# Cross-attention and sparse feed-forward: order of the loads and products where projection hands over to attention

## The chip, the cores and the metric

The kernel runs on one core of a Trainium2 chip, as one launch. The metric is device time in microseconds (us), the median of several executions. "us from the span's start" is the clock of all rows below; the span is the profiled part of one execution.

## The reference, cut to what matters

```python
# x, ctx: (32, 64, 512) float32
def attention(latents, context, Wq, Wk, Wv, Wo):      # 32 heads of 128, 4 key/value heads
    hidden = concatenate([context, latents], axis=1)  # 128 keys per sequence
    q = (latents @ Wq).reshape(b, 64, 4, 8, 128)
    k = (hidden @ Wk).reshape(b, 128, 4, 128)
    v = (hidden @ Wv).reshape(b, 128, 4, 128)
    attn = softmax(einsum('bqhgd,bkhd->bhgqk', q, k) / sqrt(128))
    out = einsum('bhgqk,bkhd->bqhgd', attn, v)
    return out.reshape(b, 64, 32 * 128) @ Wo
def feed_forward(x, c1, c2, w1, w2t):                 # 1792 hidden units in 56 blocks of 32
    blk = (x @ c1.T @ c2.T).reshape(tokens, 56, 32)
    idx = argmax(blk, -1) + arange(0, 1792, 32)       # one unit of each block is used
    h = relu(einsum('bkm,bm->bk', w1[idx], x))
    return einsum('bk,bkm->bm', h, w2t[idx])
x = x + attention(layernorm(x), ctx, Wq, Wk, Wv, Wo)
x = x + feed_forward(layernorm(x), c1, c2, w1, w2t)
```

## The kernel before, in words

Every engine has its own program, written out by hand, and the engines wait for each other by semaphores. All large products run as three passes of a split number: each operand is kept as a high part (a ScalarE copy in the reduced format) and a low part (the rest, a subtraction on VectorE or GpSimd). Three lines, L77 to L79, issue these passes wherever they occur.

**Projection.** There are 40 jobs; a job projects a pair of heads for two tiles of 512 tokens by seven half-size products (p1 to p7) instead of eight, with the sums of weights and of tokens that this needs. The weight sums (`weight_sums`, L413 to L428) run on GpSimd. The token sums (`token_sums`, L441 to L448, four subtractions of 128x1024) run on GpSimd too; `high_sums` (ScalarE) and `low_sums` (VectorE, L541) split them. There are four groups e of jobs; the first two make keys and values of the context, the last two keys, values and queries of x. TensorE runs p1 of job n, then p4 and p3 of job n-1, then p2, p6, p5 and p7 of job n. ScalarE copies a partial result at p1, p6 (`copy_u2`), p7 (`copy_u3`) and p4 (`copy_c21`), VectorE adds the others (L584). Before its `copy_u2` in group 0, ScalarE turns two pieces of the next group's context into high parts (L460), for which SyncE has to load them. Results go to DRAM (`store_job`) and come back later.

**Attention.** Sixteen steps u (token tile, key/value head), each of eight slots (one sequence each), k = 8u + j. A slot is scores, maximum (VectorE, L907), exponentials (ScalarE, L856), probabilities, transposes, and the product with the values (`times_v`). There is one bank for scores, so the scores of slot k+1 wait for the exponentials of slot k. The first step runs inside the last jobs. From slot 8 on, TensorE's loop body is: scores(k+1), `project_out` half 0, transposes(k), `project_out` half 1, `times_v`(k-1). `project_out` multiplies the finished step with a row block of Wo; it waits for the low part of the row (`wo_low`) and for the low part of the attention output (`o_low`, made by `low_o`, L899, after ScalarE's `high_o`, L847). ScalarE's body is: `high_o`(k-2), exponentials(k+1), `high_probT`(k), `high_wo`(k-6), then the rare extras: at slot 8 the two halves of step 1's values (L885), at slot 120 the feed-forward's c1 and a wait for its w1, at slots 121 to 123 w1, at slot 124 c2.

**Loads.** SyncE issues nearly all transfers in the order of its program, and a wait holds up all that stand behind it. For slot k it issues row k-6 of Wo (`load_wo`, L804), which waits until GpSimd has made the low part of the row two before (same buffer), and then that slot's other loads: queries (j = 0 to 3), keys and values (j = 4) of the next step, and at slot 120 (`load_feed_forward`, L162, L817 to L819) the first tile of the feed-forward, c1, w1 and c2.

**Hand-over to the feed-forward.** At slot 127, VectorE makes the low part of c2 in one instruction (L1296, 64x1792). At slot 128 it does statistics and normalisation of the first feed-forward tile, and the last `low_o` stands behind that.

Of the kernel before, what the change touches and what calls it, by code (L numbers as in the profile page):

```python
# [8 lines left out]
ALU = mybir.AluOpType  # L9
# [221 lines left out]
class Project:  # L231
# [205 lines left out]
    def token_sums(self, pool, e):  # L437
# [10 lines left out]
        nc.gpsimd.tensor_tensor(xf[:, self.B21], xf[:, self.B21], xf[:, self.B22], ALU.subtract).then_inc(self.t_sum, 1)  # L448

# [551 lines left out]
def project_and_attend(nc, shared, front, x, ctxT, w_pairs, wv, wo, c1, c2, w1, q_d, k_d, v_d, x1_d):  # L1001
    with ExitStack() as stack:
# [34 lines left out]
        def _(sp):  # L1037
# [8 lines left out]
            for e in GROUP_LIST:  # L1046
# [5 lines left out]
                for job in range(pr.FIRST_JOB[e], pr.FIRST_JOB[e] + pr.JOBS[e]):  # L1052
# [4 lines left out]
                    if e == 2 and job - pr.FIRST_JOB[2] in (0, 1):  # L1057
                        pr.load_x(sp, 2 + job - pr.FIRST_JOB[2])
                    if pending(job) is not None:
                        for tile in range(2):  # L1060
                            pr.store_job(sp, job - 1, tile)
# [13 lines left out]
                    if job == JOBS - 1:  # L1075
                        at.load_k(sp, 1)
                        at.load_v(sp, 1)
            for tile in range(2):
                pr.store_job(sp, JOBS - 1, tile)
            for k in range(TB, SLOTS + TB):  # L1080
                u, j = k // TB, k % TB
                at.load_wo(sp, k - TB + at.WO_AHEAD)
# [11 lines left out]
        def _(pool):  # L1094
            set_identity(nc, pool, shared.ident, shared.ident_set, shared.ident_done)
            pr.weight_sums(pool, 0)
            pr.token_sums(pool, 0)
            pr.weight_sums(pool, 1)
# [32 lines left out]
        def _(act):  # L1131
# [12 lines left out]
            for e in GROUP_LIST:  # L1144
# [14 lines left out]
                for job in range(pr.FIRST_JOB[e], pr.FIRST_JOB[e] + pr.JOBS[e]):  # L1159
# [19 lines left out]
                    if k is not None:  # L1179
                        at.high_o(act, k - 1)  # L1180
                        if k + 2 < TB:
                            at.exponentials(act, k + 2)
                        at.high_probT(act, k + 1)
                        at.high_wo(act, k - TB + at.WO_AHEAD)
                        at.high_wo(act, k + 1 - TB + at.WO_AHEAD)
                    if job == JOBS - 1:
                        at.exponentials(act, TB)
                    pr.copy_u3(act, job)
# [41 lines left out]
        def _(dve):  # L1230
# [3 lines left out]
            for i in range(4, 8):  # L1234
                pr.plain_low_dve(dve, i)
            for e in GROUP_LIST:
# [16 lines left out]
                for job in range(pr.FIRST_JOB[e], pr.FIRST_JOB[e] + pr.JOBS[e]):  # L1253
# [23 lines left out]
                    if job == 1 or at_job in (2, 4):  # L1277
                        pr.normalize(dve, 0 if job == 1 else 1 + at_job // 2)
                    if job == JOBS - 1:
                        at.maximum(dve, TB)  # L1280
                        at.probabilities(dve, TB)
                    pr.add_c22(dve, job)
# [4 lines left out]
            for k in range(TB, SLOTS + TB):  # L1287
# [6 lines left out]
                if u == at.DRAIN and j == HG - 1:  # L1294
                    dve.wait_ge(shared.c2_high, 1)
                    nc.vector.tensor_tensor(shared.c2_s[P // 2:P], at.c2_raw[P // 2:P], shared.c2_s[P // 2:P],  # L1296
                                            ALU.subtract).then_inc(shared.c2_low, 1)
# [16 lines left out]
        def _(pe):  # L1314
            pr.first_values(pe)
            for e in GROUP_LIST:
# [9 lines left out]
                for job in range(pr.FIRST_JOB[e], pr.FIRST_JOB[e] + pr.JOBS[e]):  # L1326
# [22 lines left out]
                    if job == JOBS - 1:  # L1349
                        at.scores(pe, TB)  # L1350
# [8 lines left out]
                    if job == MIXED - 1:  # L1359
                        at.scores(pe, 0)  # L1360
            for k in range(TB, SLOTS + TB):
# [459 lines left out]
```

## Time and profile before

| | |
|---|---|
| median of 3 runs | 1504.05 us (1501.86 to 1505.31) |
| the profiled execution | 1504.13 us, its span 1502.4 us |
| TensorE busy | 1469.1 us, 98% of the span |
| VectorE, ScalarE, GpSimd busy | 838.2, 765.6, 448.0 us |
| granted TensorE clock, mean | 0.997 of full speed |

How to read it: the engine that is busy 98% of the span is the one whose idle stretches can be won or lost; an idle stretch of another engine counts only where TensorE waits at its end. A timeline row gives start, duration, engine, line and operation, and in brackets the engine's idle time before the row with what released it.

### The profile page before, as it was taken

To read this page: it belongs to the slowest core of one execution; us is meant where nothing else is said; L and a number is where in the kernel's file an instruction comes from. 1 tells how busy PE (TensorE), PEld (TensorE's weight loads), DVE (VectorE), ACT (ScalarE), POOL (GpSimd) and SP (SyncE) were. 2 spreads that over 40 slices of the span, in tenths; PEclk is the share of its full clock that TensorE was granted. 3 is DMA by queue.
4 is the path that set the end of the run, shared out by engine and by line. 5 is a ranking of instruction groups with operands and counts; after the bars stand their busy time and mean duration, and the time that the engine had idled before them with its cause. 6 is when DMAs were issued, how large, how long until landed. Compare 5 with 4: busy or idle time off the path is not lost. (4 is left out here: it accounts for less than half of the span.)

```text
span 1502.4 us, 21949 instructions
## 1 busy us (share of the span) xinstructions
PE 1469.1 (98%) x7384; PEld 1215.0 (81%) x7384; DVE 838.2 (56%) x1567; ACT 765.6 (51%) x2010; POOL 448.0 (30%) x399
## 2 busy tenths in 40 slices
PE   7999999999999899999999999999989999999999
PEld 6778888888888688888888888888877787787876
DVE  6725543434457466666666666666646464564634
ACT  5454455344456366666666666666733422313222
POOL 5762345423341133333333333333425300000000
PEclk9999999999999999999999999999999999999999
DMA  7435444345643645444444554445314201020010
GB/s 254 152 119 204 168 154 154 148 147 196 216 163 113 206 134 166 141 141 163 160 134 140 168 168 132 134 166 169 136 44 168 77 29 56 1 84 1 28 43 29
DMA packets 88541, 195.55 MB, mean 130 GB/s; under 512 B 7664, under 2 KB 24048, under 8 KB 87152
## 3 DMA queue, kind: packets, MB, share of 16 engines
q1 hardware_dynamic: 87280, 188.90, 36.9%
q10 hardware_dynamic: 1152, 5.24, 0.9%
q8 instruction: 62, 1.02, 0.3%
q14 instruction: 47, 0.39, 0.1%
HBM read 135.40 MB, written 58.72 MB: 129 GB/s over the span
## 5 line engine op out<-in xcount | busy, mean ns | idle before, releaser
L828 POOL TENSOR_TENSOR at_wo_s<-at_wo_raw,at_wo_s 128x512 fp32r<-128x512 f32 x128 | 163.6, 1278 | 440.9 <-ACT at_wo_s L873 440.9
L856 ACT ACTIVATE at_e<-bank,at_negmax 128x128 f32<-128x128 f32 x512 | 180.9, 366 | 177.5 <-DVE at_negmax L907 177.4
L77 PE MATMUL bank<-at_wo_s,at_o 128*128 128x512 f32 x512 | 222.0, 434 | 5.6 <-DVE at_o L899 2.9
L79 PE MATMUL bank<-at_wo_s,at_o 128*128 128x512 f32 x512 | 202.4, 395 | 0.0
L78 PE MATMUL bank<-at_wo_s,at_o 128*128 128x512 f32 x512 | 200.9, 392 | 0.0
L584 DVE SCALAR_TENSOR_TENSOR pr_qo<-bank,pr_qo 128x512 f32<-128x512 f32 x120 | 82.6, 688 | 183.9 <-PE bank L79 103.7
L503 ACT ACTIVATE pr_qo<-bank 128x512 f32<-128x512 f32 x160 | 95.6, 598 | 174.4 <-PE bank L79 172.7
L77 PE MATMUL bank<-pr_odd,pr_wop 128*128 128x512 f32 x400 | 159.4, 399 | 2.4 <-ACT pr_qo L503 1.5
L79 PE MATMUL bank<-pr_odd,pr_wop 128*128 128x512 f32 x400 | 156.2, 391 | 0.0
L78 PE MATMUL bank<-pr_odd,pr_wop 128*128 128x512 f32 x400 | 156.1, 390 | 0.0
L953 PEld LDWEIGHTS bank<-at_k,at_q 128*128 128x128 f32 x1024 | 134.1, 192 | 17.5 <-issue 4.3
L953 PE MATMUL bank<-at_k,at_q 128*128 128x128 f32 x1024 | 136.1, 276 | 5.1 <-issue 3.9
L899 DVE TENSOR_TENSOR at_o<-bank,at_o 128x512 fp32r<-128x512 f32 x128 | 88.5, 691 | 89.5 <-ACT at_o L847 89.5
L920 DVE TENSOR_TENSOR at_prob<-at_e,at_inverse 128x256 f32<-128x256 f32 x256 | 109.4, 427 | 9.1 <-DVE at_inverse L918 0.4
L79 PEld LDWEIGHTS bank<-at_wo_s,at_o 128*128 128x128 f32 x512 | 96.3, 188 | 21.9
L77 PEld LDWEIGHTS bank<-at_wo_s,at_o 128*128 128x128 f32 x512 | 97.2, 190 | 18.2 <-issue 3.3
L918 DVE RECIPROCAL at_inverse<-at_total 128x2 f32<-128x2 f32 x256 | 42.4, 166 | 117.7 <-ACT at_e L856 117.2
L78 PEld LDWEIGHTS bank<-at_wo_s,at_o 128*128 128x128 f32 x512 | 97.5, 191 | 12.4
L856 ACT ACTIVATION_READ_ACCUMULATOR at_e<-bank,at_negmax 128x1 f32 x512 | 103.9, 203 | 0.0
L420 POOL TENSOR_TENSOR pr_wraw<-pr_wraw 128x256 f32<-128x256 f32 x40 | 34.6, 866 | 214.6 <-DMA pr_wraw<-w_pairs 214.6
L1589 ACT ACTIVATE ff_hidden<-ff_h 128x512 f32<-128x512 f32 x56 | 33.5, 598 | 122.5 <-PE ff_h L79 122.5
L1636 DVE SCALAR_TENSOR_TENSOR ff_hidden<-ff_m,ff_hidden 128x512 f32<-128x512 f32 x56 | 38.7, 691 | 99.5 <-PE ff_m L1709 99.5
(164 smaller groups left out, 3322.0 us busy)
## 6 DMA issues: line engine op xcount, KB each, us to landing
q_d<-pr_qo SPq DMA_DIRECT2D x64, 512.0 KB, 2.7
at_q<-q_d SPq DMA_DIRECT2D x64, 512.0 KB, 3.6
at_wo_raw<-wo SPq DMA_DIRECT2D x128, 256.0 KB, 2.6
pr_wraw<-w_pairs SPq DMA_DIRECT2D x40, 512.0 KB, 3.3
v_d<-pr_vo SPq DMA_DIRECT2D x32, 256.0 KB, 2.0
k_d<-pr_qo SPq DMA_DIRECT2D x16, 512.0 KB, 3.0
at_k<-k_d SPq DMA_DIRECT2D x16, 512.0 KB, 4.1
at_v_raw<-v_d SPq DMA_DIRECT2D x32, 256.0 KB, 5.2
```

What stands on the lines that cost most here:

```text
L77: nc.tensor.matmul(out, sh, mh, start=start, stop=False, skip_group_check=read_between)
L78: nc.tensor.matmul(out, sh, ml, start=False, stop=False, skip_group_check=read_between)
L79: return nc.tensor.matmul(out, sl, mh, start=False, stop=stop, skip_group_check=read_between)
L503: self.nc.scalar.activation(self.qo_part(job, head, tile), self.of_bank(job, self.bank_a(job)), ACT.Copy, scale=SCALE if self.is_key(job) ...
L584: self.nc.vector.scalar_tensor_tensor(part, of, SCALE if self.is_key(job) else 1.0, part, ALU.mult, ALU.add).then_inc(added, 1)
L828: self.nc.gpsimd.tensor_tensor(to[:, 1], self.wo_raw[:, number % 2], to[:, 0], ALU.subtract).then_inc(self.wo_low, 1)
L856: last = self.nc.scalar.activation(self.e[:, i], self.s_ps[:, i * KEYS:(i + 1) * KEYS], ACT.Exp, bias=self.negmax[:, i:i + 1], accum_out=s ...
L899: self.nc.vector.tensor_tensor(part[:, 1], self.o_ps[:].rearrange("p (h t) -> p h t", h=HG), part[:, 0], ALU.subtract).then_inc(self.o_low, 1)
L918: self.nc.vector.reciprocal(self.inverse[:, rows], self.total[:, rows]).then_inc(self.inverse_done, 1)
L920: self.nc.vector.tensor_tensor(self.prob[:, rows], self.e[:, rows], self.inverse[:, rows].unsqueeze(2).to_broadcast([P, 2, KEYS]), ALU.mul ...
L953: last = self.nc.tensor.matmul(self.s_ps[:, i * KEYS:(i + 1) * KEYS].rearrange("p (k t) -> p k t", k=2), self.q[u % 2][:, i, j], self.k[u ...
L1636: nc.vector.scalar_tensor_tensor(hidden[:, i], m_ps[1][:], 0.0, hidden[:, i], ALU.max, ALU.mult).then_inc(used_done, 1)
```

## The change

Four things are done. (1) At the last job, SyncE loads step 1's keys, row 2 of Wo and step 1's values ahead of the stores of the job before, not behind them; from slot 8 on, each slot loads one row of Wo further, so all loads of a slot stand one row later in SyncE's program. (2) The scores of slot 8 are issued behind p7 of the last job, not behind p6; ScalarE and VectorE finish that job's last copy and addition before they turn to slot 8. (3) The first group's token sums are made on VectorE, ahead of the first weights' low parts, and leave GpSimd. (4) The low part of c2 is made in four quarters, at slots 125 to 128.

```diff
+    def first_token_sums(self, dve, which):
+        nc, xf = self.nc, self.xf
+        dve.wait_ge(self.first_low, 8)
+        wait(dve, self.t_sum, which)
+        out, a, b = [(self.B11, self.B12, self.B11), (self.B12, self.B22, self.B12),
+                     (self.B22, self.B22, self.B11), (self.B21, self.B21, self.B22)][which]
+        nc.vector.tensor_tensor(xf[:, out], xf[:, a], xf[:, b], ALU.subtract).then_inc(self.t_sum, 1)
...
@@ SyncE, in the loop over jobs
+                    if job == JOBS - 1:
+                        at.load_k(sp, 1)
+                        at.load_wo(sp, 2)
+                        at.load_v(sp, 1)
                     if pending(job) is not None:
                         for tile in range(2):
                             pr.store_job(sp, job - 1, tile)
...
-                    if job == JOBS - 1:
-                        at.load_k(sp, 1)
-                        at.load_v(sp, 1)
...
-                at.load_wo(sp, k - TB + at.WO_AHEAD)
+                at.load_wo(sp, k - TB + at.WO_AHEAD + 1)
                 if u == at.DRAIN and j == 0:
                     at.load_feed_forward(sp)
@@ GpSimd
-            pr.weight_sums(pool, 0)
-            pr.token_sums(pool, 0)
-            pr.weight_sums(pool, 1)
+            for job in range(2):
+                pr.weight_sums(pool, job)
@@ ScalarE
+                    pr.copy_u3(act, job)
                     if job == JOBS - 1:
                         at.exponentials(act, TB)
-                    pr.copy_u3(act, job)
@@ VectorE
+            for which in range(4):
+                pr.first_token_sums(dve, which)
...
+                    pr.add_c22(dve, job)
                     if job == JOBS - 1:
                         at.maximum(dve, TB)
                         at.probabilities(dve, TB)
-                    pr.add_c22(dve, job)
...
-                if u == at.DRAIN and j == HG - 1:
+                if u == at.DRAIN and j >= TB - 3:
                     dve.wait_ge(shared.c2_high, 1)
-                    nc.vector.tensor_tensor(shared.c2_s[P // 2:P], at.c2_raw[P // 2:P], shared.c2_s[P // 2:P],
-                                            ALU.subtract).then_inc(shared.c2_low, 1)
+                    part = slice((j - TB + 3) * INTER // 4, (j - TB + 4) * INTER // 4)
+                    nc.vector.tensor_tensor(shared.c2_s[P // 2:P, part], at.c2_raw[P // 2:P, part],
+                                            shared.c2_s[P // 2:P, part], ALU.subtract).then_inc(shared.c2_low, 1)
+                if u == at.DRAIN + 1 and j == 0:
+                    part = slice(3 * INTER // 4, INTER)
...
@@ TensorE
                     pr.p6(pe, job)
...
-                    if job == JOBS - 1:
-                        at.scores(pe, TB)
                     pr.p5(pe, job)
...
                     if job == MIXED - 1:
                         at.scores(pe, 0)
+                    if job == JOBS - 1:
+                        at.scores(pe, TB)
```

SyncE's transfers where the last jobs end: `q_d` are stores of a job, `at_k`, `at_v_raw`, `at_q` loads for attention, `at_wo_raw` rows of Wo. Before:

```order
95 L403 DMA q_d<-pr_qo 128x1024 x2
96 L775 DMA at_q_83<-q_d 128x1024 x4
97 L403 DMA q_d<-pr_qo 128x1024 x2
98 L784 DMA at_k_85<-k_d 128x2x512
99 L795 DMA at_v_raw_89<-v_d 64x8x128 x2
100 L403 DMA q_d<-pr_qo 128x1024 x2
101 L804 DMA at_wo_raw<-wo 128x512
```

The same place now:

```order
95 L403 DMA q_d<-pr_qo 128x1024 x2
96 L784 DMA at_q_83<-q_d 128x1024 x4
97 L793 DMA at_k_85<-k_d 128x2x512
98 L813 DMA at_wo_raw<-wo 128x512
99 L804 DMA at_v_raw_89<-v_d 64x8x128 x2
100 L403 DMA q_d<-pr_qo 128x1024 x4
101 L813 DMA at_wo_raw<-wo 128x512
```

The keys, a row of Wo and the values stand ahead of two stores, and the row behind the last stores is one number higher.

SyncE's transfers at slot 120: `fr_x`, `at_c_raw` (c1, later c2) and `at_w_raw` (w1) are the feed-forward's. Before:

```order
262 L811 DMA at_x_97<-x 128x4x512
263 L804 DMA at_wo_raw<-wo 128x512 x2
264 L162 DMA fr_x<-x_d 128x2048
265 L817 DMA at_c_raw<-c 128x512
266 L818 DMA at_w_raw<-w 128x1536
267 L819 DMA at_c_raw<-c 128x1792
268 L804 DMA at_wo_raw<-wo 128x512 x13
```

The same place now:

```order
262 L820 DMA at_x_97<-x 128x4x512
263 L813 DMA at_wo_raw<-wo 128x512 x2
264 L162 DMA fr_x<-x_d 128x2048
265 L826 DMA at_c_raw<-c 128x512
266 L827 DMA at_w_raw<-w 128x1536
267 L828 DMA at_c_raw<-c 128x1792
268 L813 DMA at_wo_raw<-wo 128x512 x12
```

The order reads alike, but only 12 rows of Wo are left behind the group where 13 were: it stands behind the load of row 115, not of row 114.

TensorE at the end of the last job: `at_k,at_q` are scores (128x128), L77 to L79 with `pr_wop` the products. Before:

```order
2093 L79 MATMUL bank<-pr_odd,pr_wop 128x512
2094 L953 MATMUL bank<-at_k_85,at_q_83 128x128 x4
2095 L77 MATMUL bank<-pr_odd,pr_wop 128x512
...
2106 L79 MATMUL bank<-pr_odd,pr_wop 128x512
2107 L953 MATMUL bank<-at_k_85,at_q_83 128x128 x4
2108 L77 MATMUL bank<-pr_odd,pr_wop 128x512
```

The same place now:

```order
2104 L78 MATMUL bank<-pr_odd,pr_wop 128x512
2105 L79 MATMUL bank<-pr_odd,pr_wop 128x512
2106 L962 MATMUL bank<-at_k_85,at_q_83 128x128 x8
2107 L77 MATMUL bank<-pr_odd,pr_wop 128x512
2108 L78 MATMUL bank<-pr_odd,pr_wop 128x512
```

The scores of slots 8 and 9 were twelve matmuls (p5 and p7) apart and now follow each other directly.

## Rows read from the trace of the kernel before

**Rows 1.** The page's busy times: TensorE, share of the span, instructions.

```profile
PE 1469.1 (98%) x7384; PEld 1215.0 (81%) x7384; DVE 838.2 (56%) x1567; ACT 765.6 (51%) x2010; POOL 448.0 (30%) x399
```

**Rows 2.** Timeline of TensorE, rows after an idle stretch: start, duration, [idle, releaser].

```profile
34.41 0.50 PE L77 MATMUL bank<-pr_odd,pr_wop 128*128 128x512 f32 x1 [0.88 <-DVE pr_odd L541]
38.96 0.47 PE L77 MATMUL bank<-pr_odd,pr_wop 128*128 128x512 f32 x1 [1.49 <-ACT pr_qo L503]
56.31 0.47 PE L77 MATMUL bank<-pr_even,pr_wop 128*128 128x512 f32 x1 [1.76 <-DVE pr_qo L584]
...
505.93 1.99 PE L953 MATMUL bank<-at_k,at_q 128*128 128x128 f32 x8 [3.86 <-issue]
524.43 0.47 PE L77 MATMUL bank<-at_wo_s,at_o 128*128 128x512 f32 x1 [2.64 <-POOL at_wo_s L828]
...
1103.85 0.76 PE L77 MATMUL bank<-at_wo_s,at_o 128*128 128x512 f32 x1 [2.91 <-DVE at_o L899]
```

**Rows 3.** VectorE and ScalarE timelines, and loads of context pieces, near the start.

```profile
27.57 6.78 DVE L541 TENSOR_TENSOR pr_odd<-pr_xf,pr_odd 128x1024 fp32r<-128x1024 f32 x3
73.17 1.23 DVE L541 TENSOR_TENSOR pr_odd<-pr_xf,pr_odd 128x1024 fp32r<-128x1024 f32 x1 [1.49 <-ACT pr_odd L478]
...
37.20 1.13 ACT L460 ACTIVATE pr_odd<-pr_xf 128x512 fp32r<-128x512 f32 x2
...
L373 SPq DMA_DIRECT2D pr_xf<-ctxT x2: 376/377/378, 32.4 to 32.9; - x2
...
DMA to landing us min/median/max: 4.3/4.4/4.5
```

**Rows 4.** Timeline of SyncE's queue at the last job; landing times of the keys' loads.

```profile
500.55 0.44 SPq L784 DMA_DIRECT2D at_k<-k_d  x1
...
DMA to landing us min/median/max: 4.4/4.5/5.3
```

**Rows 5.** Timelines of VectorE, ScalarE and TensorE, slots 8 and 9.

```profile
507.96 0.69 DVE L907 TENSOR_REDUCE at_negmax<-bank 128x4 f32<-128x512 f32 x1 [6.45 <-PE bank L953]
512.06 0.69 DVE L584 SCALAR_TENSOR_TENSOR pr_qo<-bank,pr_qo 128x512 f32<-128x512 f32 x1 [1.22 <-ACT pr_qo L503]
...
509.73 0.37 ACT L856 ACTIVATE at_e<-bank,at_negmax 128x128 f32<-128x128 f32 x1
...
511.01 0.39 PE L79 MATMUL bank<-pr_odd,pr_wop 128*128 128x512 f32 x1
511.23 1.05 PE L953 MATMUL bank<-at_k,at_q 128*128 128x128 f32 x8
```

**Rows 6.** Timelines of ScalarE and VectorE, slots 8 to 10.

```profile
521.45 0.63 ACT L873 ACTIVATE at_wo_s<-at_wo_raw 128x512 fp32r<-128x512 f32 x1 [2.25 <-DMA at_wo_raw<-wo]
...
523.63 0.69 DVE L899 TENSOR_TENSOR at_o<-bank,at_o 128x512 fp32r<-128x512 f32 x1 [3.66 <-ACT at_o L847]
```

**Rows 7.** SyncE and ScalarE near slot 120, w1's landing time; slowest loads (DMA view).

```profile
1047.49 5.12 SPq L804 DMA_DIRECT2D at_wo_raw<-wo  x2
...
1053.60 0.43 SPq L818 DMA_DIRECT2D at_w_raw<-w  x1
...
1057.16 55.50 SPq L804 DMA_DIRECT2D at_wo_raw<-wo  x13
...
1061.04 0.61 ACT L847 ACTIVATE at_o<-bank 128x512 fp32r<-128x512 f32 x1
...
DMA to landing us min/median/max: 6.6/6.6/6.6
...
pr_x_in<-x SPq DMA_DIRECT2D x2, 1024.0 KB, 13.4
```

**Rows 8.** Timelines of VectorE and ScalarE, slots 127 and 128.

```profile
1093.37 3.02 DVE L1296 TENSOR_TENSOR sh_c_s<-at_c_raw,sh_c_s 64x1792 fp32r<-64x1792 f32 x1
...
1097.03 2.46 DVE L168 BATCH_NORM_STATS2 fr_stats<-fr_x 128x6 f32<-128x512 f32 x4
...
1094.09 0.60 ACT L847 ACTIVATE at_o<-bank 128x512 fp32r<-128x512 f32 x1 [0.96 <-PE bank L79]
```

More of the change, by code:

```diff
@@ L1293, in _ @@
                 at.low_probT(dve, k)
-                if u == at.DRAIN and j == HG - 1:
+                if u == at.DRAIN and j >= TB - 3:
                     dve.wait_ge(shared.c2_high, 1)
-                    nc.vector.tensor_tensor(shared.c2_s[P // 2:P], at.c2_raw[P // 2:P], shared.c2_s[P // 2:P],
-                                            ALU.subtract).then_inc(shared.c2_low, 1)
+                    part = slice((j - TB + 3) * INTER // 4, (j - TB + 4) * INTER // 4)
[3 more added lines that the diff above has]
+                    part = slice(3 * INTER // 4, INTER)
+                    nc.vector.tensor_tensor(shared.c2_s[P // 2:P, part], at.c2_raw[P // 2:P, part],
+                                            shared.c2_s[P // 2:P, part], ALU.subtract).then_inc(shared.c2_low, 1)
                 if u == at.DRAIN + 1:
```

## The prediction

> **What bounds the kernel now.** First the page's busy times: TensorE works 1469.1 us of a span of 1502.4 [rows 1], so 33.3 us of idle stretches, and stretches at the low clock, are all that a change of order can win. Then TensorE's timeline, for the rows behind an idle stretch and what released them. Three such places are touched: the first jobs (0.88, 1.49 and 1.76 us), the first slots of attention after the last job (3.86 and 2.64), and the end of attention (2.91) [rows 2]. Then, for each place, the timelines of the engines that were waited for, followed back to the transfer or instruction that came last [rows 3 to 8].
>
> **First token sums on VectorE.** GpSimd loses four sums of 128x1024, VectorE gets them, one behind the other. The trace has no such sum on VectorE; the nearest rows are its low parts of the same shape, 1.23 us alone and 6.78/3 = 2.26 each beside GpSimd [rows 3]. Four cost 4.9 to 9.0 us; I take about 7, since GpSimd's weight sums run beside them. They stand ahead of the first weights' low parts, on which p1 waits, so the whole VectorE chain behind them moves later by about what the shorter sharing with GpSimd gives back. The low parts of the sums were the 0.88 us that p6 waited for; three of them ended at 34.35 (27.57 + 6.78) and should now end about 32, ahead of p6's 33.5. But p7 of the same job waits for ScalarE's copy behind p6, which stands behind two context pieces (37.20, 1.13 us). Their loads were issued at 32.4 and 32.9 and landed 4.3 to 4.5 us later, at 36.7 and 37.35 [rows 3], behind SyncE's stores, which do not move. So the copy starts at 37.35 + 0.57 = 37.9 in place of 38.3, and p7 at 38.6 in place of 38.96: of 0.88 + 1.49 us, 0.4 comes out, and the rest stays as one longer wait. Bounds: the sums take as long as the worst low parts and p6 comes 1.6 us later (loss of 1.6), or the copy is free and the 1.76 at 56.31 goes as well (gain of 4.1). I take 0.4.
>
> **Scores of slot 8 behind p7, keys ahead of the stores.** TensorE was free for these scores at 505.93 - 3.86 = 502.07 and the keys were not there: issued at 500.55, landed 5.3 us later [rows 4]. The load waits for p3 of the job before; that stands twelve matmuls ahead of p6's end, and twelve take 2.72 us at the 0.22 to 0.23 us from one to the next [rows 5], so it can be issued at 499.4 and, at 4.5 to 5.3 us, lands at 503.9 to 504.7. TensorE now does p5 and p7 first, to 502.07 + 2.72 = 504.8, when the keys are there. The 3.86 us go. What is late next is the scores of slot 9, now directly behind, which wait for slot 8's exponentials, and ahead of these VectorE now does the last addition (L584). From p7's end (511.01 + 0.39 = 511.40) to that addition it took 0.66, the addition 0.69 [rows 5]: 504.8 + 1.35 = 506.15. From the start of the maximum to the end of the exponentials it took 509.73 + 0.37 - 507.96 = 2.14: 508.3. The scores of slot 9 started at 511.23, now at 508.35: 2.9 us gained, with a new idle stretch of about 508.35 - 505.85 = 2.5. Bounds: 1.1 (the new stretch costs the clock, below, and keys land at the late end) and 3.9 (no new wait beyond half the chain). Queued behind these scores are p4 and p3 of the last job and all of slot 8, which move with them; behind the two loads and the keys' wait on SyncE stand two stores, for which nobody waits before the loads of much later steps.
>
> **Row 2 of Wo ahead of the stores.** At slot 8 ScalarE stood 2.25 us for this row [rows 6], then had the values' high parts and `high_o` to do; `low_o` at 523.63 + 0.69 = 524.32 released TensorE at 524.43, although GpSimd is named there [rows 2, 6]. Loaded at 500, the row is there. TensorE's 2.64 shrink by 2.25: 2.3 with the values' low parts, that move along. Bounds 1.5 and 2.6.
>
> **Low part of c2 in quarters.** 3.02 us for the whole [rows 8], so 0.76 a quarter (estimate). Quarters one and two run in slots 125 and 126, where VectorE waits for ScalarE anyway; three and four stay on the chain to the last `low_o`. Without the whole, `low_o` of slot 126 waits for ScalarE's copy (1094.09 + 0.60 = 1094.7), takes its 0.6, then the fourth quarter, and the statistics start at 1096.05 in place of 1097.03 [rows 8]. TensorE's last wait here was for the `low_o` behind them, so it ends 1.0 earlier, while the idle stretch grows by the gain ahead of it and the low clock behind it lasts a little longer: 0.8. Bounds 0 (quarters one and two delay a slot by as much) and 1.8.
>
> **Loads one row later: the cost.** Each load of a slot stands behind the next row of Wo, whose load waits for GpSimd's low part, one per slot. Keys and values, issued at j = 4, are first used by ScalarE at j = 6: two slots less the delay still leave more than they take to land. Slot 120 has no such margin, since its loads are used in the same slot. Row 114 was issued at the end of the pair that ran to 1047.49 + 5.12 = 1052.61, w1 0.99 later at 1053.60, and it landed 6.6 us after, at 1060.2; ScalarE passed its wait for w1 and did `high_o` at 1061.04 without idling [rows 7]. Row 115 was issued at 1057.16. Behind it w1 is issued at about 1057.16 + 0.4 + 0.99 = 1058.55 and lands at 1065.15. ScalarE then stands for 4.1 us with `high_o`, the exponentials and the rows of Wo queued behind it. From there to slot 126 ScalarE and VectorE run without a pause but for each other, and at its end TensorE already waits for the exponentials; nothing absorbs the delay, so TensorE gets the 4.1 us, as idle pieces of under 2 us each. Bounds: 3.0 and 5.2 if w1 lands 1.1 us earlier or later.
>
> **Sum.** The profiled execution is 1504.13, 0.08 above the median of the runs, so its own time serves: 1504.13 - 0.4 - 2.9 - 2.3 - 0.8 + 4.1 = 1501.8 us. GpSimd's, ScalarE's and the remaining moves are covered by TensorE's work.
>
> **Rivals.** (a) The new idle stretch at slot 9 costs the clock. The row after 2.64 us idle ran at full length (0.47), the one after 2.91 us at the low level (0.76) [rows 2]; 2.5, if it comes out a few tenths longer, lies between. Price: from 505.93 to 511.23 it took 5.30 for what takes 1.05 + 2.72 = 3.77 at the high level [rows 2, 5], so 1.5 us: 1503.3. Against it: the chain has to be 0.2 us longer than the rows say. The Trainium skill (TensorE: Matmul & The Clock Gate, Part 1: The HAM clock gate) says that one kernel was measured with 6, 11 or 14 slow matmuls, depending on where it fell; by it this stretch may keep the clock in one execution and lose it in the next, and the sum would lie between 1501.8 and 1503.3. The rows here, one of each kind, neither show nor exclude that. (b) The feed-forward loads are hidden: the row's wait on SyncE passes earlier than I think, or w1 lands within its old slack. Then the 4.1 do not come: 1497.7. For it: only one execution shows these loads; against: the row numbers in SyncE's order and the 55.50 us of issues that follow GpSimd slot by slot. (c) The start gives all it could: GpSimd, 11 us lighter, also no longer slows the normalisation ahead of the wait at 56.31, and 1.76 more go: 1500.0. Against: that wait moves with the products before it. (d) On the other side: slot 120's loads land late. They start with 1 MB and 256 KB ahead of w1; the two 1 MB loads of x at the start took 13.4 us [rows 7]. Landing after 13.4, w1 arrives at 1072.0, ScalarE stands 10.9 us, and the time is 1501.8 + 6.8 = 1508.6. It decides against the change from a landing of 9 us (the gains of 6.4 are then used up), and shows beyond noise from 12. Against: the same four loads, with the same row of Wo ahead, took 6.6, and nothing new is in the queue.
>
> **How the numbers follow.** Less than 0.2% (3.0 us) can't be told from no change here. Chances: the forecast 0.40 (own range 1500.2 to 1503.4), (a) 0.25, (b) 0.14, (c) 0.11, (d) 0.10. Faster by over 0.2% means below 1501.0: all of (b), most of (c) and a quarter of the forecast, 0.35. Slower means above 1507.1: (d), 0.09. The rest, 0.56, is no change. The range reaches from within (b) to 1506.0, which leaves out most of (d) and the last part of (b): 1497.2 to 1506.0.
>
> **What would show it.** Right: the 3.86 gone, a wait of about 2.5 ended by ScalarE's exponentials before slot 9's scores; 2.64 down to under 0.6; p7 of the first job at 38.4 to 38.8; ScalarE idle about 4 us at slot 120 ended by the load of w1, and TensorE idle in pieces near 1065 to 1085 that sum to 4 more than before; the statistics about 1 us earlier against their slot. Wrong: no ScalarE wait for w1 (then b), a slow first matmul behind the new wait (a), p6 of the first job still waiting, or w1 landing after more than 9 us (d).

## The result, and the profile after

The changed kernel takes 1515.26 us (median of 6 runs, 1512.79 to 1519.10), the kernel before 1504.94 (6 runs, 1501.86 to 1509.68). The ratio is 1.0070, its 95% interval 1.0044 to 1.0097: about 10.5 us slower, above the forecast range. The profiled execution took 1514.83, its span 1513.1, 10.7 more than before [rows 1].

First the page's busy times of the changed kernel, to be held against [rows 1]:

```profile
PE 1471.6 (97%) x7364; PEld 1216.9 (80%) x7384; DVE 848.2 (56%) x1574; ACT 765.3 (51%) x2010; POOL 434.3 (29%) x395
```

TensorE is busy 2.5 us longer, with matmuls at the low clock, and idle 8.2 us longer. TensorE's timeline shows where; its rows answer to [rows 2] (start, duration, engine, line, operation, [idle before, releaser]; the lines of most helpers stand 9 further down):

```profile
39.54 0.77 PE L77 MATMUL bank<-pr_odd,pr_wop 128*128 128x512 f32 x1 [3.01 <-ACT pr_qo L512]
63.64 0.77 PE L77 MATMUL bank<-pr_even,pr_wop 128*128 128x512 f32 x1 [7.13 <-DVE pr_qo L593]
92.56 0.63 PE L641 MATMUL bank<-sh_ident,pr_x_in 128*128 128x128 f32 x4 [1.18 <-ACT pr_xf L474]
...
518.56 1.16 PE L962 MATMUL bank<-at_k,at_q 128*128 128x128 f32 x8 [2.65 <-ACT at_e L865]
529.36 0.47 PE L77 MATMUL bank<-at_wo_s,at_o 128*128 128x512 f32 x1 [0.29 <-issue]
...
988.79 1.16 PE L962 MATMUL bank<-at_k,at_q 128*128 128x128 f32 x8 [0.29 <-ACT at_e L865]
...
1071.53 0.47 PE L77 MATMUL bank<-at_wo_s,at_o 128*128 128x512 f32 x1 [3.11 <-DVE at_o L908]
1094.12 1.16 PE L962 MATMUL bank<-at_k,at_q 128*128 128x128 f32 x8 [0.88 <-ACT at_e L865]
...
1114.29 0.76 PE L77 MATMUL bank<-at_wo_s,at_o 128*128 128x512 f32 x1 [4.68 <-DVE at_o L908]
```

The same pieces of work in the trace before, from which the losses can be summed:

```profile
82.34 0.63 PE L632 MATMUL bank<-sh_ident,pr_x_in 128*128 128x128 f32 x4 [1.18 <-ACT pr_xf L465]
...
983.86 1.16 PE L953 MATMUL bank<-at_k,at_q 128*128 128x128 f32 x8 [0.28 <-ACT at_e L856]
...
1085.11 1.16 PE L953 MATMUL bank<-at_k,at_q 128*128 128x128 f32 x8 [0.40 <-ACT at_e L856]
```

How late the changed kernel is at each, and what each stretch adds:

| up to | before | after | late by | this stretch | forecast |
|---|---|---|---|---|---|
| first transposes of x (the start) | 82.34 | 92.56 | 10.22 | +10.2 | -0.4 |
| scores of slot 9 | 511.23 | 518.56 | 7.33 | -2.9 | -2.9 |
| product with row 2 of Wo | 524.43 | 529.36 | 4.93 | -2.4 | -2.3 |
| scores of slot 127 (slot 120's loads) | 1085.11 | 1094.12 | 9.01 | +4.1 | +4.1 |
| last product held up by `low_o` (c2) | 1103.85 | 1114.29 | 10.44 | +1.4 | -0.8 |

Three terms came out as forecast to 0.1. The start took 10.2 us where 0.4 were to be won, and c2 changed sign. VectorE's, GpSimd's and ScalarE's timelines at the start:

```profile
15.57 6.71 DVE L457 TENSOR_TENSOR pr_xf<-pr_xf 128x1024 f32<-128x1024 f32 x4
...
38.28 0.63 ACT L469 ACTIVATE pr_odd<-pr_xf 128x512 fp32r<-128x512 f32 x1 [0.35 <-DMA pr_xf<-ctxT]
38.82 0.58 ACT L512 ACTIVATE pr_qo<-bank 128x512 f32<-128x512 f32 x1
...
49.73 5.40 POOL L434 TENSOR_TENSOR pr_odd<-pr_xf,pr_odd 128x512 fp32r<-128x512 f32 x4 [2.04 <-ACT pr_odd L469]
...
52.69 1.22 DVE L91 SCALAR_TENSOR_TENSOR pr_rstd<-pr_step,pr_guess 128x4 f32<-128x4 f32 x1
53.94 8.95 DVE L572 TENSOR_SCALAR pr_x_in<-pr_x_in,pr_meanvar,pr_rstd 128x512 f32<-128x512 f32 x4
55.08 2.56 POOL L441 TENSOR_TENSOR pr_xf<-pr_xf 128x1024 f32<-128x1024 f32 x1
57.79 2.34 POOL L444 TENSOR_TENSOR pr_xf<-pr_xf 128x1024 f32<-128x1024 f32 x1
...
62.81 0.68 DVE L593 SCALAR_TENSOR_TENSOR pr_qo<-bank,pr_qo 128x512 f32<-128x512 f32 x1
```

The sums themselves cost VectorE 6.7 us, the 7 of the forecast, and the wait of p6 is gone. What was not foreseen stands further down. The four normalising instructions (L572) take 8.95 us. GpSimd makes the second group's token sums beside them, and three of the four VectorE instructions take about as long as one such sum (2.56 to 2.59 us). The addition for p3 of job 1 (L593) stands behind them on VectorE, and TensorE waits 7.13 us for it. The same pieces in the trace before, where the normalisation takes 5.14 us and is over before the sums begin:

```profile
50.43 5.14 DVE L563 TENSOR_SCALAR pr_x_in<-pr_x_in,pr_meanvar,pr_rstd 128x512 f32<-128x512 f32 x4
55.49 0.68 DVE L584 SCALAR_TENSOR_TENSOR pr_qo<-bank,pr_qo 128x512 f32<-128x512 f32 x1
56.65 2.40 POOL L441 TENSOR_TENSOR pr_xf<-pr_xf 128x1024 f32<-128x1024 f32 x1
```

The windows of the profile show what follows in the changed kernel (stretch, its length, busy time of PE, PEld, DVE, ACT, POOL, then the granted clock):

```profile
60.00:70.00 10.00, 6.36 (x15) 5.03 (x16) 6.80 (x13) 0.00 (x0) 4.95 (x3) 0.51 0.01 2
```

A granted clock of 0.51 is the lower of the two levels, so the next fourteen matmuls start 0.43 us apart and not 0.22: another 2.9 us by the transposes. Slot 120 on ScalarE and the quarters of c2 on VectorE, to be held against [rows 7, 8]:

```profile
1068.18 0.63 ACT L1221 ACTIVATE sh_c_s<-at_c_raw 128x512 fp32r<-128x512 f32 x1 [2.61 <-DMA at_c_raw<-c]
1070.06 0.60 ACT L856 ACTIVATE at_o<-bank 128x512 fp32r<-128x512 f32 x1 [1.25 <-DMA at_w_raw<-w]
...
1095.15 1.29 POOL L837 TENSOR_TENSOR at_wo_s<-at_wo_raw,at_wo_s 128x512 fp32r<-128x512 f32 x1 [4.64 <-ACT at_wo_s L882]
1095.36 1.56 DVE L1308 TENSOR_TENSOR sh_c_s<-at_c_raw,sh_c_s 64x448 fp32r<-64x448 f32 x1
...
1102.99 1.29 POOL L837 TENSOR_TENSOR at_wo_s<-at_wo_raw,at_wo_s 128x512 fp32r<-128x512 f32 x1 [0.84 <-ACT at_wo_s L882]
1103.98 0.78 DVE L1308 TENSOR_TENSOR sh_c_s<-at_c_raw,sh_c_s 64x448 fp32r<-64x448 f32 x1
```

ScalarE stood 2.61 + 1.25 = 3.9 us for c1 and w1, as forecast 4.1. The quarters took 1.56, 1.55, 0.78 and 1.61 us, and each ended 0.48 or 0.49 us after a low part of a row of Wo on GpSimd (1095.15 + 1.29 = 1096.44, and 1095.36 + 1.56 = 1096.92; 1104.28 and 1104.76 for the third). So 0.48 is a quarter's own length, and the rest is a wait for GpSimd, paid four times.

### The profile page after: what moved, and what is told of

Its sections match the earlier page's. It is cut to its first block and busy times, and to the rows that moved or that the text cites. A ratio compares the mean times of both kernels' runs of the same rounds, so it can differ in the third digit from the quotient of the medians.

```text
span 1513.1 us, 21934 instructions
## 1 busy us (share of the span) xinstructions
PE 1471.6 (97%) x7364; PEld 1216.9 (80%) x7384; DVE 848.2 (56%) x1574; ACT 765.3 (51%) x2010; POOL 434.3 (29%) x395
## 5 line engine op out<-in xcount | busy, mean ns | idle before, releaser
L77 PE MATMUL bank<-at_wo_s,at_o 128*128 128x512 f32 x512 | 222.1, 434 | 8.1 <-DVE at_o L908 7.8
L79 PE MATMUL bank<-at_wo_s,at_o 128*128 128x512 f32 x512 | 202.4, 395 | 0.0
L593 DVE SCALAR_TENSOR_TENSOR pr_qo<-bank,pr_qo 128x512 f32<-128x512 f32 x120 | 82.6, 688 | 189.4 <-PE bank L79 107.0
L77 PE MATMUL bank<-pr_odd,pr_wop 128*128 128x512 f32 x400 | 159.2, 398 | 3.1 <-ACT pr_qo L512 3.0
L79 PE MATMUL bank<-pr_odd,pr_wop 128*128 128x512 f32 x400 | 156.5, 391 | 0.0
L79 PEld LDWEIGHTS bank<-at_wo_s,at_o 128*128 128x128 f32 x512 | 96.4, 188 | 21.9
L77 PEld LDWEIGHTS bank<-at_wo_s,at_o 128*128 128x128 f32 x512 | 97.2, 190 | 21.0 <-issue 8.9
L78 PEld LDWEIGHTS bank<-at_wo_s,at_o 128*128 128x128 f32 x512 | 97.6, 191 | 12.4
L420 POOL TENSOR_TENSOR pr_wraw<-pr_wraw 128x256 f32<-128x256 f32 x40 | 31.3, 783 | 224.0 <-DMA pr_wraw<-w_pairs 224.0
```

Of the source, the lines that this page charges most:

```text
L77: nc.tensor.matmul(out, sh, mh, start=start, stop=False, skip_group_check=read_between)
L78: nc.tensor.matmul(out, sh, ml, start=False, stop=False, skip_group_check=read_between)
L79: return nc.tensor.matmul(out, sl, mh, start=False, stop=stop, skip_group_check=read_between)
L593: self.nc.vector.scalar_tensor_tensor(part, of, SCALE if self.is_key(job) else 1.0, part, ALU.mult, ALU.add).then_inc(added, 1)
```

## The experiments

Two theories for the start. *Meeting*: GpSimd, freed of the first sums, makes its second sums earlier, VectorE's normalisation is later, they meet, and the addition for p3 stands behind. *Direct cost*: the 6.7 us on VectorE push the whole start. A third possibility was that the loss is not made at the start at all. This table gives the start of each kernel's profiled execution; the text refers to its rows.

| kernel | wait before p7 | normalisation starts, takes | second sums start | p3 of job 1 starts (wait) | transposes |
|---|---|---|---|---|---|
| before | 1.49 | 50.43, 5.14 | 56.65 | 56.31 (1.76) | 82.34 |
| changed | 3.01 | 53.94, 8.95 | 55.08 | 63.64 (7.13) | 92.56 |
| sums alone | 2.43 | 48.57, 5.76 | 54.00 | 55.07 (1.56) | 81.08 |
| sums back | 1.73 | 50.47, 5.13 | 56.69 | 56.35 (1.56) | 82.38 |
| addition first | 2.66 | 56.01, 8.29 | 53.56 | no wait | 82.53 |
| second sums held | 3.36 | 51.73, 3.82 | 55.63 | 56.30 (1.53) | 82.32 |
| copy first | under 0.3 | 48.34, 5.13 | 54.55 | 54.21 (1.59) | 80.20 |
| loads alone | 2.68 | 53.68, 7.87 | 56.27 | 62.30 (5.47) | 90.94 |
| four repairs | under 0.3 | 54.73, 10.19 | 54.64 | no wait | 84.76 |
| repairs, sums held | under 0.3 | 53.95, 1.92 | 55.94 | no wait | 78.59 |

Medians are each beside the kernel before on the same chip.

**Sums alone** (the kernel before and the new function on VectorE only).

> The kernel before with one part of the change, the first token sums on VectorE. Theory (collision): GpSimd, freed of these sums, makes the second group's sums during VectorE's normalisation, each normalising instruction takes about 2.2 us in place of 1.3, and p3 of job 1 waits for the addition behind them: a wait of about 7 us there, low clock after it, the transposes near 82 us late by about 10, time 1504.9 + 10.2 = 1515.1. Rival (elsewhere): most of the 10.5 us come from the hand-over to attention and from slot 120, and what the start loses is absorbed before the last job: 1505 to 1507.

1514.29 us (8 runs, 1502.70 to 1515.38) against 1504.36, ratio 1.0061 [1.0039, 1.0082]. So this part alone costs what the whole change costs. Its runs fall apart, and the profiled one was the shortest, at 1502.70:

```profile
48.57 5.76 DVE L573 TENSOR_SCALAR pr_x_in<-pr_x_in,pr_meanvar,pr_rstd 128x512 f32<-128x512 f32 x4
54.00 2.56 POOL L441 TENSOR_TENSOR pr_xf<-pr_xf 128x1024 f32<-128x1024 f32 x1
54.25 0.68 DVE L594 SCALAR_TENSOR_TENSOR pr_qo<-bank,pr_qo 128x512 f32<-128x512 f32 x1
55.07 0.47 PE L77 MATMUL bank<-pr_even,pr_wop 128*128 128x512 f32 x1 [1.56 <-DVE pr_qo L594]
```

Here VectorE does all the extra work and the normalisation is over as the second sums begin: 1.2 us better than before at p3. That speaks against the direct cost, though by one execution; the seven longer runs, 1510.21 and above, were not profiled.

**Sums back** (the changed kernel with the first token sums on GpSimd).

```diff
-            for job in range(2):
-                pr.weight_sums(pool, job)
+            pr.weight_sums(pool, 0)
+            pr.token_sums(pool, 0)
+            pr.weight_sums(pool, 1)
```

> The changed kernel with the first token sums back on GpSimd. Theory: the start is that of before (p3 of job 1 waits under 2 us), and what is left is -2.9 (scores of slot 8) - 2.4 (row 2 of Wo) + 4.1 (slot 120) + 1.4 (c2 in quarters) = +0.2 against before: 1505.1. Rival (elsewhere): the start's loss is not what the time is made of, and this stays at 1512 or more.

1507.53 us (12 runs; eight from 1504.96 to 1508.73, four from 1515.02 to 1519.81) against 1504.36, ratio 1.0030 [1.0007, 1.0054]. The start is that of before, as expected; 2.4 more than expected remain. The profiled run shows low clock behind slot 9's wait (12.38 us from there to the product with row 2 of Wo, in the changed kernel 10.80) and slot 120's (first product 0.76, there 0.47). The four longest runs were not profiled; whether they are meetings is open.

**Addition first.**

```diff
+                    if job == 1:
+                        pr.add_c22(dve, job)
                     if job == 1 or at_job in (2, 4):
                         pr.normalize(dve, 0 if job == 1 else 1 + at_job // 2)
-                    pr.add_c22(dve, job)
+                    if job != 1:
+                        pr.add_c22(dve, job)
```

> The changed kernel, with job 1's addition for p3 put ahead of the normalisation on VectorE; the sums stay on VectorE and GpSimd still meets the normalisation. Theory (the normalisation as a cover over the addition): the normalisation is as slow as now (7 to 9 us), but p3 does not wait for it: it starts at about 56.5 in place of 63.6 and the clock is kept, another 2.9 us: 1515.3 - 10.0 = 1505.3. Rival (direct cost): the sums' 6.7 us on VectorE have delayed the whole chain, the wait only turns up at another place (a transpose or a value), and the time stays above 1513.

1506.64 us (12 runs, 1506.03 to 1509.59), ratio 1.0016 [1.0000, 1.0032]. The normalisation still met the sums and took 8.29 us, yet 8.6 us were back, and no run was above 1509.59. A smaller wait is left further on: 2.44 us at 68.77, for ScalarE's copy of the values. The large loss needs both the meeting and the addition queued behind it.

**Second sums held** (GpSimd waits for the four normalising instructions).

```diff
                     if 7 in (*pieces_of(job)[0], *pieces_of(job)[1]):
+                        if e == 0:
+                            pool.wait_ge(pr.norm_done, TC)
                         pr.token_sums(pool, e + 1)
```

> The changed kernel, with GpSimd's second group of token sums held back until the four normalising instructions of the first tile are done; the order on VectorE is that of the change. Theory (collision with these sums): the normalising instructions take 1.3 us beside the plain low parts and about 0.5 alone, in place of 2.2; p3 of job 1 starts at 57.5 in place of 63.6 with about 1 us of wait, the clock is kept there, and the time is 1515.3 - 6.1 - 2.9 = 1506.3. Rival (VectorE is simply late, or GpSimd's work of any kind slows it as much): the normalisation still takes over 7 us and the time is above 1512.

1507.60 us (12 runs, 1506.28 to 1509.01), against 1503.70, ratio 1.0015 [0.9998, 1.0031].

```profile
51.73 3.82 DVE L572 TENSOR_SCALAR pr_x_in<-pr_x_in,pr_meanvar,pr_rstd 128x512 f32<-128x512 f32 x4
55.48 0.68 DVE L593 SCALAR_TENSOR_TENSOR pr_qo<-bank,pr_qo 128x512 f32<-128x512 f32 x1
55.63 2.38 POOL L441 TENSOR_TENSOR pr_xf<-pr_xf 128x1024 f32<-128x1024 f32 x1 [1.28 <-DVE pr_x_in L572]
```

VectorE's program is that of the changed kernel, word for word; only GpSimd's sums are held, and the 7 us went. In this execution the normalisation also began 2.2 us earlier than in the changed kernel's (51.73 for 53.94), which is not the hold's doing; so the meeting is shown by all twelve runs, none above 1509.01, where the changed kernel has none below 1512.79. TensorE had no wait for the held sums.

**Copy first** (ScalarE's copy behind p6 of job 0 ahead of the two context pieces, for which it waits 2.46 + 0.35 us in the changed kernel).

```diff
+                    if job == 0:
+                        pr.copy_u2(act, job)
                     for i in pieces_of(job)[0]:
                         piece(e + 1, i)
...
-                    pr.copy_u2(act, job)
+                    if job > 0:
+                        pr.copy_u2(act, job)
```

> The changed kernel, with ScalarE's copy behind p6 of job 0 put ahead of the two context pieces; nothing else differs, so VectorE and GpSimd keep the order of the change. Theory (the trigger is the wait of p7): p7's 3.0 us shrink to about 1.2, the clock is kept behind it, normalisation starts near 49 and is over before GpSimd's sums begin, as in the one execution of the sums alone that took 1502.7; p3 starts near 55: 1515.3 - 8.6 - 2.9 = 1503.8. Rival (the collision needs no late trigger, GpSimd's earlier sums are enough): the 7 us wait of p3 stays and the time is above 1512.

1504.64 us (12 runs, eleven from 1502.25 to 1505.36, one 1514.38), ratio 0.9996 [0.9975, 1.0017]. Again nothing on VectorE or GpSimd was changed. p7 starts at 35.75, straight behind p5, and its wait of 3.01 gives way to one of 1.13 at 39.76; the normalisation is over before the sums begin:

```profile
48.34 5.13 DVE L572 TENSOR_SCALAR pr_x_in<-pr_x_in,pr_meanvar,pr_rstd 128x512 f32<-128x512 f32 x4
54.55 2.40 POOL L441 TENSOR_TENSOR pr_xf<-pr_xf 128x1024 f32<-128x1024 f32 x1
```

So in the changed kernel's order a late p7 sets the meeting off. The one run of 1514.38 was not profiled, so that nothing else can set it off is not shown. How: after a late p7 the four small instructions of the inverse root fall beside GpSimd's plain low parts, and three of them take 1.04 to 1.22 us each, in the trace before 0.16 to 0.66, so the normalisation starts 3.5 us late where p7 was 0.6 late and lost the clock.

**Slot 120's loads ahead of their row of Wo again.**

```diff
-                at.load_wo(sp, k - TB + at.WO_AHEAD + 1)
                 if u == at.DRAIN and j == 0:
                     at.load_feed_forward(sp)
+                at.load_wo(sp, k - TB + at.WO_AHEAD + 1)
```

> The changed kernel, with the feed-forward's loads at slot 120 put back ahead of that slot's row of Wo on SyncE, as they stood before. Theory: ScalarE's waits of 2.61 and 1.25 us for c1 and w1 go, and TensorE's 3.11 and 0.88 us with them: 1515.3 - 4.1 = 1511.2. Rival: these waits stand in for another limit (ScalarE and VectorE at the start of the last step), and the time falls by less than 1.

1512.57 us (6 runs) against 1504.36, ratio 1.0054 [1.0033, 1.0076]. The start still has its wait, here 7.29 us. From the scores at 989.20 to those at 1090.50 it takes 101.30 us, in the changed kernel 1094.12 - 988.79 = 105.33, before 101.25: 4.0 back.

**c2 in one instruction** (with the addition first).

> The changed kernel, with c2's low part in one instruction again, and with job 1's addition ahead of the normalisation, so that the start does not blur it (that base alone: 1506.6). Theory: the quarters cost 1.4 us, because each waits beside GpSimd's low part of a row of Wo; from the scores with 0.88 us of wait near 1086 to the products near 1106 it takes 18.7 us as before, in place of 20.2, and the time is 1505.2. Rival (the quarters save the 0.8 of the forecast and the 1.4 belong to the late loads of slot 120): the stretch takes over 20.2 and the time is 1507.4.

1503.30 us (12 runs, 1502.85 to 1506.40), ratio 0.9988 [0.9969, 1.0007]; 3.3 less than the addition first alone.

```profile
508.31 2.08 PE L962 MATMUL bank<-at_k,at_q 128*128 128x128 f32 x8 [2.66 <-ACT at_e L865]
520.61 0.47 PE L77 MATMUL bank<-at_wo_s,at_o 128*128 128x512 f32 x1 [0.30 <-issue]
...
1085.57 1.16 PE L962 MATMUL bank<-at_k,at_q 128*128 128x128 f32 x8 [0.89 <-ACT at_e L865]
...
1104.32 0.47 PE L77 MATMUL bank<-at_wo_s,at_o 128*128 128x512 f32 x1 [1.31 <-DVE at_o L908]
```

1104.32 - 1085.57 = 18.75 us in place of 20.17: the 1.4 are the quarters'. The last wait shrinks from 4.68 to 1.31. A part of that is the clock and not c2: the clock fell ahead of this wait here (matmuls 0.43 us apart from 1098.84 on), where in the trace before it fell behind a wait of 2.91 [rows 2]. From the wait to the end of the span it then took 1.7 us less than with the addition first alone.

**Scores alone** and **loads alone** (each half of the hand-over on the kernel before; slot 120's loads in their old place).

> The kernel before with one part of the change, the scores of slot 8 behind p7; the loads stay where they were. Theory (keys and scores are one gain, bounded by the keys' landing): the keys land at about 505.9 as before, so the scores still wait about 1 us behind p7, slot 9's scores start 1.8 earlier than before, and the 2.64 us for row 2 of Wo stay: 1503.7 - 1.8 = 1501.9. Rival (the order of the products alone gives the gain): the full 2.9.

> The kernel before with one part of the change, the loads of step 1's keys, of row 2 of Wo and of step 1's values ahead of the stores (and a row of Wo more in each slot, with the feed-forward's loads in their old place); scores stay behind p6. Theory: the wait of 3.86 us shrinks to about 2.2, and the wait of 2.64 us to 0.3: 1503.7 - 1.7 - 2.4 = 1499.6. Rival (the loads land no earlier, since they meet the loads of queries and weights): both waits stay within 0.5 us and the time is 1503.

Scores alone: 1504.00 us against 1503.80, ratio 1.0011 [0.9991, 1.0031]. Loads alone: 1497.46 us (12 runs; eight from 1493.90 to 1497.95, four from 1505.22 to 1506.43), ratio 0.9953 [0.9929, 0.9976]. Both missed, in opposite directions. From the first transposes to the scores at 983.86 before, it took 901.52 us; with the scores alone 0.6 less, with the loads alone 6.4 less, with both 5.3 less. With the scores alone two waits stand in place of the 3.86: 1.28 us for the keys and 2.32 for slot 8's exponentials, with the low clock behind them. The profiled run of the loads alone is one of the four:

```profile
39.65 0.47 PE L77 MATMUL bank<-pr_odd,pr_wop 128*128 128x512 f32 x1 [2.68 <-ACT pr_qo L512]
...
53.68 7.87 DVE L572 TENSOR_SCALAR pr_x_in<-pr_x_in,pr_meanvar,pr_rstd 128x512 f32<-128x512 f32 x4
56.27 2.52 POOL L441 TENSOR_TENSOR pr_xf<-pr_xf 128x1024 f32<-128x1024 f32 x1
...
62.30 0.77 PE L77 MATMUL bank<-pr_even,pr_wop 128*128 128x512 f32 x1 [5.47 <-DVE pr_qo L593]
...
512.09 1.13 PE L962 MATMUL bank<-at_k,at_q 128*128 128x128 f32 x8 [1.44 <-issue]
```

Two things are to be seen. The meeting occurs here too, although this kernel has its token sums on GpSimd as before: p7 came late, here behind 3.49 us in which ScalarE stood for a weight sum of GpSimd, and a wait of 5.47 us at p3 followed. And the scores of slot 8, behind p6, wait only 1.44 us for their keys.

**Four repairs** (addition first, copy first, slot 120's loads, c2 whole).

> The changed kernel with four repairs: job 1's addition ahead of the normalisation, job 0's copy behind p6 ahead of the two context pieces, the feed-forward's loads ahead of slot 120's row of Wo, c2's low part in one instruction. Theory (the four losses are separate and each repair takes away its own): the start is 0.9 + 0.5 + 1.7 better than before, scores and Wo give 2.9 + 2.4, slot 120 and c2 are as before: 1504.4 - 8.4 = 1496.0. Rival (the losses share a cause, or a wait taken away comes back at the next limit): not below 1500.

1501.07 us (12 runs) against 1503.70, ratio 0.9969 [0.9951, 0.9987]: 5 us short of the expectation.

```profile
54.73 10.19 DVE L572 TENSOR_SCALAR pr_x_in<-pr_x_in,pr_meanvar,pr_rstd 128x512 f32<-128x512 f32 x4
...
68.56 0.20 ACT L491 ACTIVATE pr_std<-pr_var 128x4 f32<-128x4 f32 x1 [7.42 <-DVE pr_var L565]
...
69.39 0.47 PE L77 MATMUL bank<-pr_wv_s,pr_odd 128*128 128x512 f32 x1 [3.46 <-ACT pr_vo L531]
```

The meeting is still there, although p7 was early: the addition that was moved up waits 2.72 us for ScalarE's copy, and the normalisation behind it begins at 54.73. The wait of TensorE has moved: the next tile's statistics stand behind the normalisation, ScalarE waits 7.42 us for them, and the values' copies queue behind its root.

**Repairs, sums held**, and the same with the first sums on GpSimd.

> The changed kernel with the four repairs together and GpSimd's second group of sums held behind the normalisation. Theory (in the run of the four repairs the normalisation still met those sums, took 10.2 us and now made ScalarE's root, and with it the values, wait 3.5 us): the normalisation takes 4 to 5 us, that wait goes, p3 does not wait either, the transposes near 82.3 start at about 78.6, and the time is 1503.7 - 3.7 - 5.3 = 1494.7. Rival (the values wait for something else): the 3.5 us stay and the time is 1500 or more.

> As the run with the sums held back, but the first token sums are on GpSimd, as before, and nothing is held back, since GpSimd comes to its second group later of itself. Theory (the third part of the change is worth no more than p6's 0.88 us): the transposes start about 1 us later than there, 1495.7. Rival (VectorE's sums are the better place by more): 1498 or more; rival (they are worth nothing): the same time within 0.5.

Sums held: 1495.99 us (6 runs, 1494.19 to 1496.92) against 1503.80, ratio 0.9941 [0.9921, 0.9961]; the normalisation takes 1.92 us, as it does alone, and between p7 and the transposes at 78.59 one wait is left, 1.22 us at 40.02. Sums on GpSimd: 1498.78 us, ratio 0.9967 [0.9950, 0.9983]; there nothing was held back, the sums met the normalisation again (9.08 us), and the values waited 1.50. So this pair does not measure the sums' place alone.

**Scores behind p6 again**, all else as in the run with the sums held; and **the kernel before with the copy first**.

> As the run with all repairs and the sums held back, but the scores of slot 8 stand behind p6 again, as before the change; the loads stay ahead of the stores. Theory (given the early loads the moved scores cost time, because slot 9's scores then stand directly behind them and wait 2.65 us; with the loads alone the stretch from the transposes near 82 us to the scores near 984 took 6.4 less than before, with both 5.3): 1496.0 - 1.1 = 1494.9, scores of slot 8 wait about 1.4 us, those of slot 9 not. Rival (the 6.4 came from elsewhere in that run): the same 1496 within 0.3, and the stretch stays at 5.3 less than before.

> The kernel before, with only ScalarE's copy behind p6 of job 0 put ahead of the two context pieces. Theory (the few executions of before above 1509 are the same meeting of normalisation and sums, set off when p7 waits longer): p7 waits about 0.5 in place of 1.5, no execution of twelve is above 1509, and the median falls by 1.0 to 1502.8. Rival (those executions have another cause): about 2 of 12 stay above 1509.

Scores behind p6: 1494.46 us (6 runs, 1492.05 to 1495.25) against 1505.94, ratio 0.9914 [0.9888, 0.9940], the best kernel here.

```profile
500.55 1.13 PE L962 MATMUL bank<-at_k,at_q 128*128 128x128 f32 x8 [1.39 <-issue]
515.12 0.47 PE L77 MATMUL bank<-at_wo_s,at_o 128*128 128x512 f32 x1 [0.28 <-issue]
```

From its transposes (79.45) to the product with row 2 of Wo it takes 435.67 us, with the scores moved 516.97 - 78.59 = 438.38. Before with the copy first: 1502.08 us, ratio 0.9976 [0.9954, 0.9998], p7's wait 0.49. One of its 12 runs was above 1509 (1509.85), of the kernel before 21 of 105 in the four comparisons. Both fit the theory, but a count of one in twelve does not prove it, and no run of the kernel before above 1509 was profiled: that these are meetings too is likely, not shown.

## Why the prediction was wrong

**The start: the failed step.** The prediction said of the first token sums that "the whole VectorE chain behind them moves later by about what the shorter sharing with GpSimd gives back", with a loss of at most 1.6, and rival (c) counted the lighter GpSimd as a gain for the normalisation. Both looked at what the sums do where they are, and what GpSimd would meet later stood in no term of the sum. GpSimd's program runs on: the time it saved brought its next sums 1.6 us forward, onto a normalisation that came 3.5 us later. The rows for it were in the trace before: second sums at 56.65, 1.1 us behind the end of a normalisation on whose heels the waited-for addition stood. The runs with the second sums held and with the addition first show the two links one by one; +10.2 stands where -0.4 was forecast.

**p7 of the first job.** Forecast at 38.4 to 38.8, "one longer wait" of about 2; it came at 39.54 after 3.01. The two context pieces ahead of the copy were issued 0.3 us later and took 4.6 and 5.1 us to land, before 4.3 and 4.5, so the copy was late, and the longer wait cost the clock (first matmul 0.77; in the run with the second sums held 3.36 did not). SyncE's issues of four pieces, before and after, show what else moved:

```profile
32.39 4.47 SPq L373 DMA_DIRECT2D pr_xf<-ctxT  x4
32.66 2.10 SPq L373 DMA_DIRECT2D pr_xf<-ctxT  x4
```

The last two pieces wait for the fourth low part of the first sums, which ended at 36.03 before and at 33.94 after, so they now go out beside the first two. That this is why the first two landed later is likely, not shown. The copy first shows that the wait is the trigger.

**Scores and keys.** The 3.86 us went, the new wait is 2.65 (forecast about 2.5), and the sum -2.9 is met, in part by luck: the clock was kept, which it was in three of ten executions with this wait. The attribution was wrong: the loads do it, and the scores' move takes 1.1 back where the clock is kept, 2.7 where it is lost. Behind p6 the 1.4 us left for the keys are followed by p5 and p7, which cover slot 8's exponentials; behind p7 nothing does. Rival (a) did not come true in the changed kernel's profiled execution and is otherwise common: behind the same 2.65 or 2.66 us, the way to the product with row 2 of Wo took 10.8 us in three of the profiled kernels and 12.3 to 12.4 in seven, 1.5 apart, its price. The Trainium skill (TensorE: Matmul & The Clock Gate, Part 1: The HAM clock gate) says that one kernel's number of slow matmuls at its start differs from run to run; these rows, behind a wait in mid-kernel and of kernels that differ elsewhere, are in line with it.

**Row 2 of Wo, and slot 120.** -2.4 for -2.3, and +4.1 for +4.1; rivals (b) and (d) fall. The loads' order on SyncE and the landing times of the trace were enough for the size. The shape was another: ScalarE stood first for c1 (2.61) and only then for w1 (1.25), and most of TensorE's loss is one wait of 3.11, not pieces of under 2.

**c2: a mis-sized term.** The prediction took 0.76 a quarter, a fourth of the whole's 3.02 [rows 8]. But the whole held a wait for GpSimd, whose row stands in the trace before:

```profile
1093.21 1.29 POOL L828 TENSOR_TENSOR at_wo_s<-at_wo_raw,at_wo_s 128x512 fp32r<-128x512 f32 x1 [1.42 <-ACT at_wo_s L873]
```

It ended at 1094.50, and the whole at 1096.39: 1.89 of work, four times 0.47, and 1.1 of wait. Cut in four, the waits are 5.5 - 1.9 = 3.6. The first two quarters delay `low_o` and the exponentials, the last stands ahead of the statistics, which came 1.4 us later against the last scores (13.3 us behind them, before 11.9) and not 1.0 earlier: +1.4 for -0.8.

## What to carry to other kernels

When work leaves an engine, follow that engine's program on to its next long instructions and ask whom they will now meet; the loss here lay 40 us behind the edit, in instructions that nobody touched. Look for an instruction that is waited for behind one that is not, on the engine that the meeting slows: moving job 1's addition up gave back 8.6 us. And when a load and a use are moved together, run each alone, for here one carried the whole gain and the other cost part of it.

## What the runs showed of the hardware

Some VectorE instructions take about as long as what GpSimd has running: a 128x512 normalisation 0.54 us alone, 1.29 beside low parts (5.14 for four, beside four of 5.73), up to 2.59 in the changed kernel beside sums of 2.4; a 128x4 step of the root 0.16 alone, 1.22 beside low parts. Others did not slow: the statistics (L546, L555) took 2.46 us for four beside GpSimd's sums and without them, and the addition that reads a bank (L593) 0.68 beside a sum. The Trainium skill (SBUF — State Buffer, Who interferes with whom) says that the pair of ports which the two engines share is held for a whole instruction and that the other one "fully blocks", for VectorE instructions with two SBUF inputs or in a mode with two ports, and for no others; the rows agree with both halves.

One and the same kernel's times fall into two groups, some 9 to 12 us between their medians: 1502.70 and 1510.21 to 1515.38 with the sums alone, 1493.90 to 1497.95 and 1505.22 to 1506.43 with the loads alone. Of each kernel one execution was profiled, without the meeting in the short one and with it in the long one; that the start parts the groups is likely, not shown.
